# A transformer block on one core: the projection's bias added by VectorE, transposes in another bank, weight work spread out

**Profiler page.** The page is one execution under the profiler, slowest core; times in us unless marked ns, Lnnn a source line. Parts: engine busy times, 40 slices in busy tenths (PEclk is TensorE's granted clock), DMA queues, the critical chain, the costliest instruction groups (busy, mean ns, idle before and its releaser), DMA issues. The chain is left out here.

```text
span 1299.6 us, 42671 instructions
## 1 busy us (share of the span) xinstructions
PE 1207.4 (93%) x18622; PEld 742.2 (57%) x18622; DVE 1160.7 (89%) x2187; ACT 707.3 (54%) x949; POOL 341.8 (26%) x403
## 2 busy tenths in 40 slices
PE   7888889999999999999999999999867999999997
PEld 4554346556556555555555655555435667767675
DVE  5777989999999999999999999999948999999995
ACT  2334047767677767677767776777742233232232
POOL 3445011021021021121121121111223554454442
PEclk9989889999999999999999999999988999999999
DMA  6669624025025026025025024101101111111100
GB/s 181 215 188 169 180 45 72 14 55 90 14 56 92 9 53 95 12 53 93 14 53 92 16 52 84 24 12 21 31 19 30 49 41 45 37 41 45 37 29 21
DMA packets 94360, 80.57 MB, mean 62 GB/s; under 512 B 37594, under 2 KB 82780, under 8 KB 94174
## 3 DMA queue, kind: packets, MB, share of 16 engines
q1 hardware_dynamic: 91002, 74.70, 25.5%
q10 hardware_dynamic: 3172, 3.15, 0.8%
HBM read 51.72 MB, written 26.08 MB: 60 GB/s over the span
## 5 line engine op out<-in xcount | busy, mean ns | idle before, releaser
L990 DVE TENSOR_REDUCE part_max<-banks 128x1 f32<-128x512 f32 (+3 forms) x1120 | 697.3, 669 | 45.4 <-PE banks L925 23.7
L1091 ACT ACTIVATE probs<-banks 128x1024 f32<-128x1024 f32 (+3 forms) x640 | 542.0, 895 | 245.8 <-PE banks L949 244.9
L920 PE MATMUL banks<-k_in,q_in 96*32 96x512 bf16 (+3 forms) x5120 | 442.2, 352 | 22.4 <-DVE part_max L990 19.8
L949 PE MATMUL banks<-q_in,k_in 99*32 99x512 bf16 (+3 forms) x5120 | 348.0, 349 | 2.2 <-DMA q_in<-neg_rows_dram 1.4
L902 PE MATMUL banks<-probs,v_in 128*32 128x256 f32 (+2 forms) x4608 | 338.3, 369 | 8.3 <-POOL probs L1135 7.7
L920 PEld LDWEIGHTS banks<-k_in,q_in 96*32 96x32 bf16 x5120 | 146.6, 95 | 143.9 <-DVE part_max L990 60.3
L1135 POOL TENSOR_SCALAR_AFFINE_SELECT probs<-probs 128x512 f32<-128x512 f32 x128 | 83.8, 655 | 407.1 <-ACT probs L1091 407.1
L949 PEld LDWEIGHTS banks<-q_in,k_in 99*32 99x32 bf16 x5120 | 135.4, 97 | 94.5 <-ACT probs L1091 9.3
L902 PEld LDWEIGHTS banks<-probs,v_in 128*32 128x32 f32 x4608 | 133.5, 110 | 90.7 <-POOL probs L1135 14.6
L1439 PE MATMUL banks<-spare,hqT 128*128 128x352 f32 x512 | 159.0, 464 | 4.7 <-ACT hqT L1424 4.7
L1439 PEld LDWEIGHTS banks<-spare,hqT 128*128 128x128 f32 x512 | 98.1, 192 | 55.4 <-ACT hqT L1424 5.6
(11 more groups left out here) (123 smaller groups left out, 1025.9 us busy)
## 6 DMA issues: line engine op xcount, KB each, us to landing
q_in<-q_parts SPq DMA_DIRECT2D x48, 192.0 KB, 4.6
k_in<-k_parts SPq DMA_DIRECT2D x48, 192.0 KB, 5.0
q_parts<-spare SPq DMA_DIRECT2D x16, 384.0 KB, 3.8
k_parts<-spare SPq DMA_DIRECT2D x16, 384.0 KB, 5.5
v_rows<-spare SPq DMA_DIRECT2D x8, 512.0 KB, 6.6
v_stage<-v_rows SPq DMA_DIRECT2D x8, 512.0 KB, 4.3
inv_rep<-inverse_sums SPq DMA_DIRECT2D x128, 32.0 KB, 2.1
y_cols<-o_sb SPq DMA_DIRECT2D x128, 32.0 KB, 1.7
```

Of the source, the lines that this page charges most:

```text
L920: mm = pe.matmul(banks[c:c + STRIP, bank, at:at + keys], q_in[0:KR, first + i, q0 + c:q0 + c + STRIP], k_in[0:KR, first + i, j * GT:j * GT ...
L949: mm = pe.matmul(sT[c:c + STRIP, h, lo:GT], k_in[:, buf * QUAD + h, kt * P + c:kt * P + c + STRIP], q_in[:, buf * QUAD + h, qb * GT + lo:( ...
L990: dve.reduce_max(part_max[:, qb % 2, h0:h0 + nh, t, j:j + 1], banks[:, bank, 0:nh * keys].rearrange("p (h k) -> p h k", h=nh), AX.X).then_ ...
L1091: act.activation(probs[:, s % 2, 2 * p:2 * p + 2, lo:GT], sT[:, 2 * p:2 * p + 2, lo:GT], ACT.Exp)\
```

**Old kernel.**

| | before |
|---|---|
| median time | 1299.08 us |
| profiled execution: time, span | 1301.35 us, 1299.6 us |
| busy: TensorE, VectorE, ScalarE, GpSimd | 1207.4, 1160.7, 707.3, 341.8 us |
| 1040 to 1240 us, five stretches of 40 us: VectorE busy | 38.28, 38.27, 38.30, 38.19, 38.30 us |
| the same, TensorE busy | 38.45, 38.41, 38.09, 38.44, 38.44 us |
| 920 to 960 us: TensorE, VectorE busy; granted clock | 32.41, 31.42 us; 0.91 |

**Task.**

```python
mod = (silu(c) @ wmod).reshape(2, 6, 1, 256)           # c: 2x256
sa, ca, ga, sb, cb, gb = (mod[:, i] for i in range(6))
ga = (2 * (ga >= 0) - 1) * max(abs(ga), 0.25)          # gb likewise
h = layernorm(x) * (1 + ca) + sa                       # x: 2x2048x256
x = x + ga * (causal_attention(h, w_attn, b_attn, heads=16) @ w_proj + b_proj)
h = layernorm(x) * (1 + cb) + sb
x = x + gb * ffn(h)
# ffn: gate = q(h) @ q(w_gate).T; up = q(h) @ q(w_up).T; q(silu(gate) * up) @ q(w_down).T   (inner width 704)
# q: blocks of 16 along the last dimension; scale = max|block| / 6, values rounded to the FP4 grid, times scale
```

**Modification.** VectorE now adds the gated bias to x, behind the output's addition; GpSimd's addition is gone. The last two of six transposes of the FFN's hidden tile go to bank 0 instead of the ends of banks 2 and 3, and come before the other four, and so do ScalarE's copies; TensorE no longer waits there for the SiLU, but waits for the copy ahead of the transposes that share bank 0. In the front stage the four operations that scale a weight piece are no longer done ahead of a group's remainders but between them. In the last attention quad the 14 moves begin earlier and lie further apart, each kind as soon as its own pieces are rounded, and the scratch places of the rounding change.

```diff
--- before.py
+++ after.py
@@ -396,16 +396,21 @@
                 dve.scalar_tensor_tensor(out=rest[:, m, :], in0=banks[:, 2 + m, :], scalar=bqk[:, m, b:b + 1],
                                          in1=parts[:, u, m, 0, :], op0=ALU.add, op1=ALU.subtract).then_inc(rest_ok, 1)
 
-            def weight_scale(i):
+            scale_links = [Chain(dve, scale_own, 3 * i) for i in range(6)]
+
+            def weight_scale(i, m):
 
                 weights, scale, inv = weight_piece(kept, i)
-                links = Chain(dve, scale_own, 3 * i)
-                dve.wait_ge(raw_in, 48)
-                links(dve.tensor_reduce(inv, blocks16(weights), AX.X, ALU.max, apply_absolute_value=True))
-                links(dve.tensor_scalar(scale, inv, GROW / 6.0, 1e-12 * GROW, ALU.mult, ALU.max))
-                links(dve.reciprocal(inv, scale))
-                dve.tensor_tensor(blocks16(weights), blocks16(weights), widen16(inv), ALU.mult)\
-                   .then_inc(kept["normed"], 1)
+                links = scale_links[i]
+                if m == 0:
+                    dve.wait_ge(raw_in, 48)
+                    links(dve.tensor_reduce(inv, blocks16(weights), AX.X, ALU.max, apply_absolute_value=True))
+                if m == 1:
+                    links(dve.tensor_scalar(scale, inv, GROW / 6.0, 1e-12 * GROW, ALU.mult, ALU.max))
+                    links(dve.reciprocal(inv, scale))
+                if m == 2:
+                    dve.tensor_tensor(blocks16(weights), blocks16(weights), widen16(inv), ALU.mult)\
+                       .then_inc(kept["normed"], 1)
 
             def take_v(n):
 
@@ -450,11 +455,11 @@
                     normalise(n + 1)
                 if n + 2 < N:
                     take_moments(n + 2)
-                if n >= 2:
-                    weight_scale(n - 2)
                 for what, m in ORDER:
                     if what == "first":
                         first_rest(n, m)
+                        if n >= 2:
+                            weight_scale(n - 2, m)
                 if n == 1:
                     fold(1)
                 take_v(n)
@@ -590,7 +595,10 @@
 BIG_QUADS, BIG_AT = (4, 5, 6), {13: 0, 29: 1}
 ROUND_AT = {20: 0, 21: 1, 23: 2, 24: 3, 26: 4, 27: 5}
 GATE_AT, FOLD_AT = {29: 0, 30: 3}, 32
-MOVE_FROM, MOVES = 31, 2 * 2 * CT + 3 * CT
+MOVES = 2 * 2 * CT + 3 * CT
+MOVE_AT = [96, 99, 102, 105, 112, 115, 118, 121, 132, 135, 138, 141, 144, 147]
+MOVE_NEEDS = {0: 2, 2 * CT: 4, 4 * CT: 6}
+MAG_PLACE = [3, 4, 5, 0, 1, 2]
 AHEAD = [u for u in range(NU) if UNITS[u][0] < 2 or (UNITS[u][0] == 2 and UNITS[u][1] < 3)]
 BEHIND = [u for u in range(NU) if u not in AHEAD]
 HALF = 20
@@ -644,7 +652,7 @@
         if closes(u):
             wanted.append((place + TURN_AFTER, ("max", (ahead, UNITS[u][0]))))
     if kind == "last":
-        wanted += [(MOVE_FROM * SLOTS + 2 * i, ("move", i)) for i in range(MOVES)]
+        wanted += [(MOVE_AT[i], ("move", i)) for i in range(MOVES)]
     for place, event in sorted(wanted):
         events[min(place, NS * SLOTS - 1)].append(event)
     return [events[s * SLOTS:(s + 1) * SLOTS] for s in range(NS)]
@@ -967,8 +975,8 @@
                             pe.transpose(banks[:, bank, :].bitcast(BF16)[0:48, 0:P],
                                          neg3[:].rearrange("p a b -> p (a b)"), identb[:]).then_inc(neg_turned, 1)
                         else:
-                            if which == 0:
-                                pe.wait_ge(quantised, 6)
+                            if which in MOVE_NEEDS:
+                                pe.wait_ge(quantised, MOVE_NEEDS[which])
                             for part, at, w in moves[which][1]:
                                 tr = pe.transpose(banks[0:moves[which][0], bank, at:at + w], part, identf[0:w, 0:w])
                             tr.then_inc(wt_mm, 1)
@@ -1008,7 +1016,7 @@
                     else:
                         rows, _, width, copies = moves[which]
                         dve.wait_ge(wt_mm, which + 1)
-                        if which == 0:
+                        if which == 4 * CT:
                             dve.wait_ge(gates_ok, 2)
                         for dst, gate in copies:
                             turned = banks[0:rows, bank, 0:width]
@@ -1036,12 +1044,12 @@
                     act.wait_ge(kept["parts_out"][u], 16 * 2 * CT * NG)
                     act.wait_ge(kept["v_out"][u], 16 * NG)
             act.wait_ge(kept["normed"], i + 1)
-            act.activation(magnitude[0:weights.shape[0], i, 0:weights.shape[1]], weights, ACT.Abs, scale=UP * BELOW)\
+            act.activation(magnitude[0:weights.shape[0], MAG_PLACE[i], 0:weights.shape[1]], weights, ACT.Abs, scale=UP * BELOW)\
                .then_inc(magic, 1)
 
         def weight_round(dve, i):
             weights, scale, inv = weight_piece(kept, i)
-            big = magnitude[0:weights.shape[0], i, 0:weights.shape[1]]
+            big = magnitude[0:weights.shape[0], MAG_PLACE[i], 0:weights.shape[1]]
             dve.wait_ge(magic, i + 1)
             links = Chain(dve, round_own, 2 * i)
             links(dve.scalar_tensor_tensor(out=weights, in0=big, scalar=FLOOR, in1=weights, op0=ALU.max, op1=ALU.subtract))
@@ -1294,10 +1302,6 @@
                     pool.wait_ge(pool_own, n + 1)
                     pool.tensor_tensor(rstd[:, b:b + 1], rstd[:, b:b + 1], kept["nhalf"][:, 0:1], ALU.pow)\
                         .then_inc(rstd_ok, 1)
-                if (t := tile(s, par, 1)):
-                    n, b = t
-                    pool.wait_ge(x_in[b], 16 * turn(n, b))
-                    pool.tensor_tensor(xt[:, b, :], xt[:, b, :], gab[:, b, :], ALU.add).then_inc(x_biased, 1)
                 if (t := tile(s, par, 5)):
                     n, b = t
                     pool.wait_ge(q2["rounded"], n + 1)
@@ -1336,6 +1340,10 @@
                     dve.wait_ge(down_mm, n + 1)
                     need(dve, out_done[b], 16 * (turn(n, b) - 1))
                     dve.tensor_tensor(out_sb[:, b, :], banks[:, 7, 0:C], x2_of(n), ALU.add).then_inc(out_ok, 1)
+                if (t := tile(s, par, 1)):
+                    n, b = t
+                    dve.wait_ge(x_in[b], 16 * turn(n, b))
+                    dve.tensor_tensor(xt[:, b, :], xt[:, b, :], gab[:, b, :], ALU.add).then_inc(x_biased, 1)
                 if early:
                     n, b = early
                     wait_apart(dve, x2_ok, n + 1, passed)
@@ -1376,7 +1384,7 @@
                     n, b = late
                     dve.wait_ge(silu_ok, n + 1)
                     dve.wait_ge(up_mm, n + 1)
-                    need(dve, h2Tb_mm, n - 1)
+                    need(dve, h2Ta_mm, n - 1)
                     dve.tensor_tensor(act_in[:, b, 0:I].rearrange("p (a n) -> p a n", a=2),
                                       gate[:, b, :].rearrange("p (a n) -> p a n", a=2),
                                       banks[:, 4:6, 0:HI], ALU.mult).then_inc(h_ok, 1)
@@ -1406,12 +1414,13 @@
                        .then_inc(silu_ok, 1)
                 if (t := tile(s, par, 6)):
                     n, b = t
+                    act.wait_ge(h2Tb_mm, n + 1)
+                    need(act, down_mm, n)
+                    act.activation(h2T[:, 4:NK, :], banks[:, 0, 0:2 * P].rearrange("p (k n) -> p k n", n=P), ACT.Copy)\
+                       .then_inc(h2Tb_ok, 1)
                     act.wait_ge(h2Ta_mm, n + 1)
-                    need(act, down_mm, n)
                     act.activation(h2T[:, 0:4, :], banks[:, 6, :].rearrange("p (k n) -> p k n", n=P), ACT.Copy)\
                        .then_inc(h2Ta_ok, 1)
-                    act.wait_ge(h2Tb_mm, n + 1)
-                    act.activation(h2T[:, 4:NK, :], banks[:, 2:4, HI:HI + P], ACT.Copy).then_inc(h2Tb_ok, 1)
                 if (t := tile(s, par, 2)):
                     n, b = t
                     act.wait_ge(q1["normed"], n + 1)
@@ -1442,16 +1451,14 @@
                 if (t := tile(s, par, 6)):
                     n, b = t
                     pe.wait_ge(q2["quantised"], n + 1)
+                    need(pe, h2Tb_ok, n)
+                    for k in range(4, NK):
+                        tr = pe.transpose(banks[:, 0, (k - 4) * P:(k - 3) * P], act_in[:, b, k * P:(k + 1) * P], identf[:])
+                    tr.then_inc(h2Tb_mm, 1)
                     need(pe, h2Ta_ok, n)
                     for k in range(4):
                         tr = pe.transpose(banks[:, 6, k * P:(k + 1) * P], act_in[:, b, k * P:(k + 1) * P], identf[:])
                     tr.then_inc(h2Ta_mm, 1)
-
-                    need(pe, silu_ok, min(s - 3, NTILE) if isinstance(s, int) else s - 3)
-                    need(pe, h2Tb_ok, n)
-                    for k in range(4, NK):
-                        tr = pe.transpose(banks[:, k - 2, HI:HI + P], act_in[:, b, k * P:(k + 1) * P], identf[:])
-                    tr.then_inc(h2Tb_mm, 1)
                 if (t := tile(s, par, 1)):
                     n, b = t
```

(2 more changed lines are left out.)

**Forecast.** VectorE was taken to set the last stage's period; its loss of 13 us there and gains of 7 us in front and 6 us in the last attention quad sum to about zero: 1300 us, range 1289 to 1311.

**After the run.** The kernel now needs 0.55% more time.

The kernel takes 1305.14 us (1303.81 to 1307.93) against 1298.97 us of the kernel before in the same comparison, 10 runs each: a ratio of 1.0055, 95% interval 1.0041 to 1.0068, so 6 to 7 us slower (6.2 by the medians, 7.1 by the ratio). The profiled execution took 1303.91 us, its span is 1302.2 us.

A forecast was written before the change was run, and what follows sets the result against it.

The forecast's parts named there:

- two gains of 7 and 6 us: Front stage, spread weight scaling: -7 us; last attention quad, earlier and spread moves: -6 us.
- a loss of 13 us: Last stage, bias addition on VectorE: nearly +0.48 us per tile, +13 us over 28 tiles.
- the outcome held likeliest (within 0.5%): Whole kernel: time within 0.5% of the kernel before, chance 0.40.
- the one held least likely (slower): Whole kernel: slower, both gains hide behind DMA and the rounding, only the loss stays, 1311 us; chance 0.28.
- The loss per tile: Last stage's middle tiles: held addition 1.2 us, less 0.27 and 0.46 given back, nearly +0.48 us per tile.
- That VectorE sets the period: Last stage's middle tiles: VectorE has no idle time, TensorE some slack, so only VectorE's gains or losses count.
- The front stage: Weight scaling cut into VectorE's gaps waiting for ScalarE: a little over 1 us for each of six groups, -7 us.
- The last attention quad: Earlier, spread moves take away most of TensorE's 4.09 us wait and of the slow clock after it: -6 us.
- The transposes' new bank: Last stage: takes a wait off TensorE, which isn't the bound, and saves under 1 us at the drain.

**Why the prediction was right in its main cause and wrong in the balance.**

The forecast was 1300 us, two gains of 7 and 6 us against a loss of 13 us, with 1289 to 1311 us as range; measured were 1305.14 us, a ratio of 1.0055. So the time lies within the range, at the edge between the outcome held likeliest (within 0.5%) and the one held least likely (slower). The main cause of the slowdown is the projection's bias on VectorE: with that addition put back on GpSimd, and everything else as changed, the kernel took 1290.63 us, 0.74% less than before the change; with the addition alone moved to VectorE, and nothing else, it took 1313.15 us, 0.89% more.

- *The loss per tile* was forecast from three durations: the addition held to about 1.2 us while GpSimd runs its 1.39 us multiplication, the rounding operation behind it freed of 0.27, the normalising operation freed of 0.46 us. All three came so: 1.22, 0.39 instead of 0.67, and 0.48 instead of 0.94 us. The net was 0.40 us per tile, not 0.48, because an instruction adds to the period what lies between its start and the next one's, 1.14 us here, and not its full 1.22.
- This agrees with the Trainium skill, "SBUF — State Buffer", section "Who interferes with whom": a VectorE instruction with two SBUF inputs contends with a GpSimd instruction that reads SBUF, and the second to start waits for the first to finish. The addition began 0.45 us after the multiplication and ended 0.28 us after it. The output's addition, with one input in PSUM, was not held by the same multiplication (0.41 us), as the section says too. Beside GpSimd's 128x1 power the trace differs from that rule: a VectorE multiplication with two SBUF inputs that began in the middle of it took 0.42 us.
- *That VectorE sets the period*, and TensorE has slack, was a premise, though both were busy for some 38 of 40 us. It held: with the addition five instructions later on VectorE and TensorE's work unchanged, the period fell from 10.07 to 9.46 us, below the 9.67 of the kernel before.
- *A step that was missing*: the loss of the FFN stage was 14.2 us and not 28 times a net cost. The ordinary steps give 27 x 0.40 = 10.8 us. One step gives 13.61 - 10.54, that is 3.1 us more: the load of x comes late there, because its DMA queue stands behind the store of attention's last block. GpSimd used to take that wait of 2.10 us at a cost to VectorE of 0.1 us; VectorE, early in its step, stood 3.46 us. The rest of the stage, its start and its end, comes to 0.3 us. That the total lies near the forecast 13 us is partly luck: the cost per tile was forecast too high, and the late load was left out.
- *The front stage* was forecast to gain 7 us. It ended 6.5 us earlier, although the scaling's multiplications took 10.6 us of VectorE instead of 6.7 in their new places, beside GpSimd's subtractions: by the trace the same kind of collision, which the forecast had not expected there. With the scaling put back in one piece the time rose by 3.0 us by the medians and 1.3 by the ratios, within the noise of the two comparisons; in the traces attention's last maxima came 6.0 us later with it in one piece (three traces) than spread (four), by the means. The step that may have failed took a stage's earlier end for the kernel's; how much of it arrives stays open.
- *The last attention quad* was forecast to gain 6 us, as most of a 4.09 us wait and of the slow clock after it would go. With the moves put back late the kernel took 1308.63 us, 3.6 us above the changed kernel by the ratios, and the last quad 4.6 us longer in the trace. The step that failed: the wait did not go, it moved. The first early move stood 2.73 us for the rounding of its pieces, and the clock fell after it: 0.68 in the 10 us from 920, against 0.71 in the 10 us from 940 before.
- *The transposes' new bank* was forecast to be off the bound, and was: with the addition back on GpSimd the FFN stage takes 327.71 us, before the change 327.63. But the forecast of up to 1 us saved at the drain, the last tiles of the stage, was wrong in sign. From the last tile's 704-wide maximum to its output addition it now takes 11.90 us instead of 11.54, and the step before it 7.89 instead of 7.62. All five traces with the new bank show this, and neither of the two without it: the down projection begins with the four transposes that now come last, and stands for their copy.

The drain in the two timelines, TensorE's last down projection, before and after:

```profile
1293.20 2.83 PE L1479 MATMUL banks<-spare,h2T 128*128 128x256 f32 x12 [0.56 <-ACT h2T L1411]
```

```profile
1296.69 2.83 PE L1488 MATMUL banks<-spare,h2T 128*128 128x256 f32 x12 [0.78 <-ACT h2T L1422]
```

**What to carry to other kernels.**

Before work moves from GpSimd to VectorE, or to another place on VectorE, look at what GpSimd does at the moment at which VectorE would begin it: right behind the output's addition the new one took 1.22 us and the kernel took 1305.14 us, five instructions later it took 0.42 us and the kernel took 1286.82 us, 1.1% less than before the change. Look also at which engine will then stand for a late load, and where in its step. And when work is moved earlier to remove a wait, check that its own inputs are ready there, or the wait moves along.

**What the runs showed that was not expected.**

With the bias added on VectorE just ahead of the first normalising operation, the period is shorter than with the addition on GpSimd, 9.46 us instead of 9.67, and the kernel took 1286.82 us against 1290.63. There the addition stands between two instructions that it doesn't depend on, overlaps with both, and costs 0.25 us of VectorE's time and not its full 0.42, while GpSimd's 256-wide addition, by holding the normalising operation, had cost VectorE 0.46 us. So GpSimd's "free" addition was dearer to VectorE than doing it itself.
